# A decoder layer on one core: splits done in place, x1 rows copied inside the chip, the bias and second adapter factor as two float32r matmuls, and a new order of groups and queues

### What is the reference?

```python
x = layernorm(x + attn(x, Wq, Wk, Wv, Wo))      # 16 heads of 64, rotary, causal
a = einsum('bqd,bkd->bqk', x, ctx)              # ctx: 8 x 375 x 1024
x = layernorm(x + einsum('bqk,bkd->bqd', softmax(a), ctx))
y = einsum('bsd,od->bso', x, weight) + bias
lo = einsum('bsr,bor->bso', einsum('bsd,brd->bsr', x, A[adapter]), B[adapter])   # rank 16
x = layernorm(x + y + where(use_lora, lo, 0))
```

### What does the change do?

- The context's raw pieces land in `cf_lo`'s own place (`cf_raw` is the same memory), where the rest is formed in place; so do the feed-forward blocks and the second half of `wo` (`half_raw`, in the place of the rest), and the adapter's factors `a_raw` and `b_raw`. No rings are left. A context piece now waits at SP until the scores of the sequence before have used its quarter, a feed-forward block until the last projection group on its half is done.
- x1 rows are copied from `x_t` to `row` directly, in the pieces in which tiles and rows overlap (`pieces`, `copy_row`); `row` has three buffers, `y_t` four.
- The bias and second factor are two float32r matmuls (`b_hi`, `b_lo`) with `t_both`, which holds the masked sums rounded in rows 0 to 47, ones from row 32 on for the bias row, and their rest in rows 64 on. VectorE forms them with two instructions for each sequence that a tile touches.
- `low_rank` works on a tile of 128 tokens, seven times, inside `ffn(i, 0)` behind its third slice.
- The orders of all engines and SP are new. TensorE's first groups are (3, 0), (0, 1), (1, 1), (2, 1) where they were (0, 1), (1, 1), (2, 1), (3, 0); feed-forward groups start behind the last projection group, among the context's steps, and reach the end spread out.

```diff
-GROUPS = ([(0, 0), (1, 0), (2, 0), (0, 1), (1, 1), (2, 1), (3, 0), (4, 0), (5, 0), (6, 0),
+GROUPS = ([(0, 0), (1, 0), (2, 0), (3, 0), (0, 1), (1, 1), (2, 1), (4, 0), (5, 0), (3, 1), (6, 0),
...
+def pieces(b):
+
+    t, out = b * S, []
+    while t < b * S + S:
+        i, r = divmod(t, P)
+        n = min(P - r, b * S + S - t)
+        out.append((i, r, t - b * S, n))
+        t += n
+    return out
...
-        cf_raw = [at(f"cf_raw{i}", [P, CK, LKP], W0 + 32768 + 3008 * i) for i in range(2)]
+        cf_raw = at("cf_raw", [P, KT, LKP], X0 + 32768 + 12032)
...
             def load_cf(m):
                 b, j = divmod(m, CJ)
-                if m >= 2:
-                    sp.wait_ge(cf_rest, m - 1)
+                if b:
+                    sp.wait_ge(cscored, CJ * (b - 1) + j + 1)
...
+            def copy_row(b, which):
+                if b >= ROWS:
+                    sp.wait_ge(turned, 2 * AT_TURN[f"b{b - ROWS}"] + 2)
+                i, r, s, n = pieces(b)[which]
                 sp.wait_ge(x1_ready, i + 1)
+                sp.dma_start(row[b % ROWS][s:s + n, :], x_t[i % 4][r:r + n, :]
+                             ).then_inc(row_in[which][b % ROWS], 16)
...
-            load_cf(0)
-            load_cf(1)
+            for m in range(4):
+                load_cf(m)
             for i in range(4):
                 sp.wait_ge(wo_rest, 2 * i + 2)
                 load_x(i)
...
                 for k in range(KT):
                     part(1, i, n, k, GROUP[g], ends=False)
+                    if n == 0 and k == 2:
+                        low_rank(i, turns)
+                pe.wait_ge(b_rest, 1)
+                pe.wait_ge(t_rest, 2 * i + 2)
-                pe.matmul(GROUP[g][:, :], t_low[:, tile_of(i)], b_low[:, 4 * n:4 * n + 4, :],
+                pe.matmul(GROUP[g][:, :], t_both[:, tile_of(i)], b_hi[:, 4 * n:4 * n + 4, :],
+                          start=False, stop=False)
+                pe.matmul(GROUP[g][:, :], t_both[:, tile_of(i)], b_lo[:, 4 * n:4 * n + 4, :],
                           start=False, stop=True).then_inc(group_done, 1)
...
+            pe.wait_ge(heads_rest, 2 * PAIRS)
+            wo(3, 0)
             wo(0, 1)
             wo(1, 1)
-            pe.wait_ge(heads_rest, 2 * PAIRS)
+            turn_tile(0)
             wo(2, 1)
...
+            wo(6, 1)
+            turn_cprob(3, 0)
             turn_row(2)
-            wo(5, 1)
+            ffn(0, 0, 4)
...
+            def mask_t(i):
+                dve.wait_ge(t_part_kept, i + 1)
+                dve.tensor_tensor(t_sum[:, :], CTURN[0:RA, 0:P], t_sum[:, :],
                                   ALU.add).then_inc(t_added, 1)
...
+                for b, _, r, n in segments(i):
+                    cols = slice(i * P + r, i * P + r + n)
+                    dve.tensor_scalar(t_both[0:RA, cols], t_sum[:, r:r + n], sel[:, b:b + 1], None,
+                                      ALU.mult).then_inc(t_rounded, 1)
...
+                    dve.scalar_tensor_tensor(out=t_both[SECOND:SECOND + RA, cols],
+                                             in0=t_sum[:, r:r + n], scalar=sel[:, b:b + 1],
+                                             in1=t_both[0:RA, cols].bitcast(F32),
+                                             op0=ALU.mult, op1=ALU.subtract).then_inc(t_rest, 1)
```

More of the change, by code:

```diff
@@ L38 @@
 TILES = B * S // P
+ROWS = 3
 HALF = D // 2
@@ L64, in group_of, with piece_in, copies_of @@
     return next(g for g in range(WO * ffn, WO * ffn + WO) if GROUPS[g] == (i, n))
+def pieces(b):
[6 more added lines that the diff above has]
+    return out
+def piece_in(b, which):
+    return 16 * sum(len(pieces(c)) > which for c in range(b % ROWS, b + 1, ROWS))
+def copies_of(i):
+    return [(b, n) for b in range(B) for n, piece in enumerate(pieces(b)) if piece[0] == i]
 def tokens_of(b):
@@ new lines, in _, with store_y @@
+            sp.dma_start(b_raw[:, :, :], ffn_w[1:KT + 1, :, KT, :].rearrange("j p c -> p j c")
+                         ).then_inc(b_in, 16)
+            def store_y(i):
+                sp.wait_ge(y_ready, i + 1)
+                sp.dma_start(out_rows[tile_of(i), :], y_t[i % 4][:, :]).then_inc(y_out[i % 4], 16)
+            copy_row(0, 0)
+            copy_row(1, 0)
+            load_x(4)
+            for m in range(4, 8):
+                load_cf(m)
+            copy_row(1, 1)
+            copy_row(2, 0)
@@ new lines, in _ @@
+            for u in range(4, 8):
+                load_ff(u)
+            copy_row(4, 0)
+            load_ct(3)
+            for m in range(16, 20):
+                load_cf(m)
+            copy_row(4, 1)
+            copy_row(5, 0)
+            for u in range(8, 12):
+                load_ff(u)
+            load_ct(4)
+            for m in range(20, 24):
+                load_cf(m)
+            copy_row(5, 1)
+            copy_row(6, 0)
+            for u in range(12, 16):
+                load_ff(u)
@@ L1018, in _ @@
+            round_turned("a5")
+            norm_x2(3)
+            for u in range(8, 12):
+                round_ff(u)
+            keep_t_part(1)
+            cross_exp(4)
             round_cf(20)
             round_cf(21)
[L1020 to L1021 removed]
+            keep_cprob_t(4)
+            keep_y(1, 0)
+            round_turned("b3")
             round_cf(22)
             round_cf(23)
[L1024 to L1026 removed]
@@ L1040, in _ @@
+            cross_exp(5)
+            for m in range(24, 28):
+                round_cf(m)
+            keep_y(0, 1)
             keep_cprob_t(5)
-            round_turned("a6")
             round_turned("b4")
-            round_ff(12)
+            norm_y(0)
+            keep_y(1, 1)
+            norm_x2(5)
+            cross_exp(6)
             round_cf(28)
             round_cf(29)
-            cross_exp(6)
-            norm_x2(5)
+            keep_y(2, 1)
+            keep_cprob_t(6)
+            round_turned("b5")
@@ L1254, in add_row @@
                 dve.reciprocal(ctop[:, b, 3:4], ctop[:, b, 2:3]).then_inc(cinverted, 1)
-                dve.wait_ge(row_in[b % 2], 16 * (b // 2) + 16)
+                for n in range(len(pieces(b))):
+                    dve.wait_ge(row_in[n][b % ROWS], piece_in(b, n))
                 dve.wait_ge(ct_used, CC * b + CC)
@@ L1454, in _ @@
             power(1, 0, S)
-            for m in range(12, 16):
-                rest_cf(m)
-            power(1, 1, S)
+            rest_cf(8)
+            rest_cf(9)
+            power(0, 3, P)
+            rest_cf(10)
+            rest_cf(11)
+            power(1, 1, S)
+            rest_cf(12)
+            rest_cf(13)
+            power(0, 4, P)
+            rest_cf(14)
+            rest_cf(15)
+            for u in range(4):
+                add_one(u)
             rest_ff(0)
             rest_ff(1)
+            power(0, 5, P)
```

647 lines of the change are left out of this document (281 added, 366 removed).

### What does the profiler show before the change?

One profiled execution on the slowest core, in us unless ns is written; L12 is line 12 of the kernel. 1 busy time (PEld: TensorE's weight loads), 2 busy tenths in 40 slices (PEclk: granted clock), 3 DMA queues, 4 the chain that ended last, 5 costly groups with the idle time before them and its releaser, 6 DMA issues.

```text
span 597.3 us, 7889 instructions
## 1 busy us (share of the span) xinstructions
PE 568.0 (95%) x3064; PEld 469.8 (79%) x3064; DVE 198.0 (33%) x436; ACT 222.9 (37%) x528; POOL 214.8 (36%) x175
## 2 busy tenths in 40 slices
PE   6999999999999999999998889999968899999996
PEld 3898989888989888988886677777665677677774
DVE  5713315142240522405323322336533323321111
ACT  4214425334252433425652143254534543131111
POOL 4243433153332513510527234465734646010000
PEclk8799999999999999999999979999997999999999
DMA  8412112021210214000079685778686575011001
GB/s 334 170 35 72 36 35 72 1 71 35 72 36 1 71 36 146 33 1 0 1 220 209 141 269 149 208 200 246 204 256 180 185 234 170 1 59 47 36 35 70
DMA packets 23220, 65.40 MB, mean 109 GB/s; under 512 B 3288, under 2 KB 3928, under 8 KB 23184
## 3 DMA queue, kind: packets, MB, share of 16 engines
q1 hardware_dynamic: 22640, 64.73, 35.6%
q10 hardware_dynamic: 544, 0.18, 0.1%
HBM read 57.55 MB, written 7.34 MB: 109 GB/s over the span
## 4 chain that ended last, share of the span: by engine, by line
PE 79%; DMA 8%; POOL 6%; ACT 3%; DVE 2%; issue 1%; SPq 0%; ACTq 0%; POOLq 0%
PE bank L401 40%; PE bank L558 18%; DMA cf_raw<-ctx_feat 7%; PE bank L648 6%; POOL cf_lo L1409 4%; PE bank L422 3%; PE bank L452 2%; PE bank L441 2%; PE bank L623 2%; PE bank L589 2%; ACT cf_hi L894 1%; PE bank L611 1%; PE bank L414 1%; DMA w_raw<-qkv_w 1%; POOL wo L1402 1%
## 5 line engine op out<-in xcount | busy, mean ns | idle before, releaser
L401 PE MATMUL bank<-x_hi,w_hi 128*128 128x448 f32 x384 | 146.3, 381 | 4.1 <-DVE x_lo L1102 4.1
L401 PE MATMUL bank<-x_lo,w_hi 128*128 128x448 f32 x384 | 141.8, 369 | 0.0
L401 PE MATMUL bank<-x_hi,w_lo 128*128 128x448 f32 x384 | 141.6, 369 | 0.0
L1409 POOL TENSOR_TENSOR cf_lo<-cf_raw,cf_hi 128x752 fp32r<-128x752 f32 x32 | 57.5, 1813 | 75.2 <-ACT cf_hi L894 75.2
L401 PEld LDWEIGHTS bank<-x_hi,w_hi 128*128 128x128 f32 x384 | 73.2, 191 | 13.6 <-issue 3.4
L401 PEld LDWEIGHTS bank<-x_hi,w_lo 128*128 128x128 f32 x384 | 73.2, 191 | 5.9
L401 PEld LDWEIGHTS bank<-x_lo,w_hi 128*128 128x128 f32 x384 | 73.3, 191 | 5.0
L558 PE MATMUL bank<-wo,act_hi 128*128 128x512 f32 x224 | 71.7, 401 | 2.0 <-POOL wo L1402 2.0
L558 PE MATMUL bank<-ffn,act_hi 128*128 128x512 f32 x224 | 73.1, 407 | 0.0
L1376 POOL TENSOR_TENSOR w_lo<-w_mix,w_hi 128x1024 fp32r<-128x1024 f32 x15 | 38.3, 2554 | 89.6 <-ACT w_hi L772 88.4
L791 ACT ACTIVATE prob<-prob,shift 112x112 f32<-112x112 f32 x128 | 47.9, 376 | 42.4 <-DVE shift L1150 42.4
(11 more groups left out here) (106 smaller groups left out, 786.7 us busy)
## 6 DMA issues: line engine op xcount, KB each, us to landing
w_raw<-qkv_w SPq DMA_DIRECT2D x24, 512.0 KB, 3.4
cf_raw<-ctx_feat SPq DMA_DIRECT2D x32, 376.0 KB, 4.4
ctx_tok<-ctx_tok SPq DMA_DIRECT2D x24, 448.0 KB
ff_raw<-ffn_w SPq DMA_DIRECT2D x18, 256.0 KB, 6.3
wo_raw<-wo_w SPq DMA_DIRECT2D x16, 256.0 KB, 5.9
x_raw<-x_feat SPq DMA_DIRECT2D x8, 448.0 KB, 8.1
x_rows<-x_t SPq DMA_DIRECT2D x7, 512.0 KB, 4.8
row<-x_rows SPq DMA_DIRECT2D x8, 448.0 KB, 4.1
```

The lines of the kernel that those rows point to most:

```text
L401: last = pe.matmul(to[:, 0:HT], a[:, k, :], b[:, k, HT * h:HT * h + HT], start=(k == 0 and b is x_hi and a is w_hi[w]), stop=(k == KT - 1 ...
L1409: pool.tensor_tensor(cf_lo[:, CK * j:CK * j + CK, :], cf_raw[m % 2][:, :, :], cf_hi[:, CK * j:CK * j + CK, :].bitcast(F32), ALU.subtract). ...
```

### How long did it take before?

| | |
|---|---|
| median of the runs | 595.35 us |
| lowest, highest of 2 runs | 592.81, 597.89 us |
| the profiled execution | 599.21 us |
| its span, first to last instruction | 597.3 us |
| mean granted TensorE clock | 0.978 |

### What was expected?

TensorE's queue, busy 568.0 of 597.3 us, was taken as the bound. Terms -22.5 (holes and clock), -5.6, +3.0 and +4.0 sum to -21.1 us, giving 578.1 or 574.3 by base; predicted 576, range 567 to 590.

### Did it help?

Change in run time: -2.9%.

The kernel after the change takes 576.19 us (median of 11 runs, 575.46 to 580.68) against 593.85 us before (10 runs, 591.41 to 597.89) on the same chip. The ratio is 0.9712, 95% interval 0.9676 to 0.9748: 17.7 us or 2.9% faster. The prediction was 576 us.

The account below looks back on a forecast made before the run.

Parts of the forecast that it names:

- holes that go: TensorE's waits after the attention stage, before an output-projection group, x1 and x2 transposes and a bias matmul, vanish: -17.8 us.
- first adapter factor: Four blocks of 16 matmuls at 224 columns become seven at 128, taken at 1.4 us a block: +3.0 us.
- holes that come: New TensorE waits found by walking the new queues, plus an allowance for unseen ones: +4.0 us, from 0 to 15.
- x1 rows at 0: Copying x1 rows inside the chip saves 0: TensorE waited for no row transfer, covered by two groups (11 us).
- (a): New hole at 322: group (3, first half) reuses a bank whose add needs x of tile 0: 0.7 us (0 to 3).
- (b): New hole near 422, behind projection group (6, second): ScalarE's longer queue delays context 3's exponential: 1.5 us (0 to 4).
- (c): New hole at the first bias matmul: ScalarE normalises tile 6 first, then five short VectorE instructions: 0.8 us (0 to 2).
- (d): Allowance for every new TensorE hole the prediction did not see: 1.0 us (0 to 6).
- None is as long as the 2.0 us that left the clock at 1.00, so no clock loss: New holes are shorter than the profiled wait before the second output-projection group, so TensorE's clock costs nothing behind them.
- VectorE blocked by GpSimd: Rival: masking instructions ahead of bias matmuls wait out GpSimd context splits, seven times, 12.3 us in all: 588 us, chance 0.05.
- The first rival: Waits move to context pieces, which hold up everything behind them in SP's queue: 585 to 587 us, chance 0.18.
- beyond its slack: Rival: context pieces land later than 17.5 us, so each of seven steps waits: 618 us, slower than before, chance 0.05.

Follow-up runs that it names:

- experiment 5: Kernel before, with GpSimd's reciprocal root of tile 0 behind two context splits instead of four: 595.08 us, ratio 1.0026.
- experiment 6: Experiment 5's kernel, with ScalarE's normalisation of tile 0 also moved, behind two context roundings instead of four: 595.70 us, ratio 1.0025 to the kernel before.
- experiment 7: Experiment 6's kernel, with the rounding of tile 5's transposes also moved ahead of two context pieces: 594.28 us, ratio 1.0018 to the kernel before.
- experiment 8: Kernel after, with the ring's waits put back, so a context piece loads only when the piece two before is split: 581.11 us, ratio 0.9790.
- experiment 9: Kernel before with experiment 7's moves, context pieces and second weight half in place, SP's old order except first pieces: 628.23 us, ratio 1.0578.
- experiment 10: Kernel after, with x1 rows stored to memory and read back in the same pieces: 579.44 us, ratio 0.9757.
- experiment 12: Experiment 1's kernel, with GpSimd's last four feed-forward splits also waiting for the mask of tile 2: 571.45 us, ratio 0.9612.
- experiment 1: Kernel after, with two GpSimd waits that hold context and feed-forward splits until the masks of tiles 0 and 1 are done: 572.47 us, ratio 0.9641.
- experiment 2: Kernel after, with two GpSimd subtractions, results unread, added beside each mask of tiles 4 to 6: 582.67 us, one execution.
- experiment 3: Experiment 2's kernel, with two GpSimd memsets, which only write, in place of the subtractions: 581.47 us, one execution.

### Why was the prediction right, and where it was not?

The number was right to 0.2 us; its steps were not all so. The sum, -21.1 us, is to be held against the tails of the two profiles it was made from and for: 279.5 - 258.8 = 20.7.

| term | forecast | measured |
|---|---|---|
| holes that go | -17.8 | -17.8 |
| clock behind them | -4.7 | -4.7 (the same rows; after has none of it) |
| bias and second factor | -5.6 | 14 x (0.48 - 0.86) = -5.3 |
| first adapter factor | +3.0 | 7 x 1.37 - 6.8 = +2.8 |
| holes that come | +4.0 | +3.7 |
| clock behind those | 0 | 1.33 + 0.56 = +1.9 |
| sum | -21.1 | -19.4; the tails say -20.7 |

- *Holes that go*: right, all of them. The working named the context pieces' ring and the queue order as the cause of the first. Experiments 5 to 9 show that neither alone gives the gain: order alone 0, ring alone some 5 us, and pieces in place with the old SP queue lose 34 us. What the prediction treated as one step, "split in place, all four first pieces issued", lost time in the one run that had it without SP's new queue. The new order of groups, which protects the second weight half (2.0 us), was not tried by itself. And the first large hole is 4.7 us in one profile of before and 0.5 in the other, so that its place in the sum is that of one execution.
- *Bias* and *first adapter factor*: right, both within 0.3 us; the block took 1.37 us where 1.4 was taken. The figure of the Trainium skill ("TensorE: Matmul & The Clock Gate", Back-to-back issue gap) had given +2.3; a pair here took 1.37/16 = 0.086 us, so the trace lies by the row-based value, though near both.
- *x1 rows at 0*: not contradicted (experiment 10), with up to 3 us left open.
- *Holes that come*: the sum was right by chance. (a), 0.7 at 322, and (b), 1.5 near 422, did not come: the walk of ScalarE's queue was too pessimistic, the exponential was done at 419.5 and its transposes began at 420.96. (c), the first bias matmul, measured 2.6 us against 0.8, but not by its own mechanism: in experiment 12, where no split meets the mask, TensorE does not wait there at all. The 2.6 belong to the rival below, and so do the 1.1 us that fall to (d), 1.0 for the unseen.
- *"None is as long as the 2.0 us that left the clock at 1.00, so no clock loss"*: wrong. The 2.6 us hole was followed by 0.59. The size of (c) is one reason; the other is that the 2.0 us were read from one execution. The same wait left 1.00 behind it in before and in experiments 5 and 9, and 0.50 in the second profile of before and in experiments 6 and 7.
- *The step that failed* is the rejection of the rival "VectorE blocked by GpSimd". Its evidence was that the old masking took 383 to 402 ns in all four cases. I read the durations and not what ran beside them. Two of the four did lie beside context splits, but each began only in the last 0.2 us of one: GpSimd's pairs ran from 469.19 for 3.69 us and from 490.87 for 3.71, their first halves ended at 471.00 and 492.69, and the masks began at 470.85 and 492.53. There was hardly anything left to wait for. And the second halves, beside which the masks then ran, took 1.92 and 1.94 us, the longest of all 32 context splits, whose median is 1.81 (line 1409: 1770/1810/1937 ns). So "this trace shows no instruction lengthened by it" was wrong: two were lengthened by some 0.1 us, on GpSimd's side. The trace spoke for the rule, faintly, and not against it. The rule cost 5.6 to 6.0 us here, at two masks of seven (a third was lengthened within the 1.7 us that are covered), where the rival had priced all seven at 12.3.
- *The first rival*, a piece that holds up SP's queue, is not what after does, but is what experiment 9 does: 628 us. That this lies near the 618 of "beyond its slack" is chance, as that sum was for seven late landings. It was the right danger; that the new queue averts it is argued above and not shown by a run of its own.
- *The base*. The sum's own profile had a tail 3.8 us longer than the second one has. Against the second, the gain in tails is 16.9 us instead of 20.7, and the 17.7 between the medians lies between the two. From the median of ten runs, 593.85, the sum would have led to 572.8, 3.4 us too low. That the forecast of 576 met the time to 0.2 us is luck. It came from a first median 1.5 us above the later one, and from the choice of a number between two bases.

Left open: the 1.3 us between the sum of the terms and the tails, and how the gain divides between the order of groups and the queue of SP.

### What carries over to other kernels?

Before ruling a contention out by an unchanged duration, look up in the other engine's timeline what ran beside each of those instructions, how much of it was left, and whether the other engine's instruction was the one that grew. Where one ring is taken out, walk the queue that issues its loads: a wait on a later event holds back everything queued behind it. Pieces in place were worth some 5 us in the new kernel and cost 34 us in the old one. And make the sum from an execution whose holes recur in a second profile.

### What was not expected of the hardware?

- A VectorE instruction of 0.25 us stood 5.11 us through four GpSimd splits in a row (experiment 1), while in experiment 2 each kind of masking stood through one split only and GpSimd's pair then took 3.68 us instead of 3.52. What decides who gets in between two splits was not found.
- A memset on GpSimd, which reads nothing, held up a one-input `tensor_scalar` of 48 columns for 2.2 us, and not the two-input instruction behind it (experiment 3).
- The same wait does not always lower the clock. TensorE's waits of 2.0 to 3.2 us, over all profiles here and from 300 us on, are 17: behind 13 the granted clock fell to 0.50 (1.2 GHz), behind 4 it stayed at 1.00 (2.4 GHz), three of 2.0 us and the one of 3.1 in experiment 10. At full clock no wait of up to 1.7 us lowered it, and every one of 4.7 us or more did.
- Two executions of the same kernel differ by 2.9 us at the end of the attention, with a granted clock of 0.77 against 1.00 from 15 to 30 us; in that window the first ran 56 matmuls and the second 69. In both the clock fell to 0.50 behind a wait of 2.7 us that ended near 10.5 us; it came back at 22 us in the first and at 14.5 in the second. All runs of before lie between 589.9 and 599.2 us, so this is a good part of their scatter; what sets it was not tried.
